# A graph layer on one core: the signs of the adjacency turned by transposing DMA transfers in fp8 pairs, and VectorE's steps ordered by semaphores in place of drains

## What was changed

The sign is written in fp8, with the column `u` and the column `2048 + u` of a tile side by side, so that a pair of them is a two-byte element. One transposing DMA transfer from SyncE turns the 128x2048 pairs of a tile into `maskT` with the pair kept together; TensorE's transposes and ScalarE's copies of them are gone, and `maskT` now holds the signs themselves. All readers of `maskT` (the products, and `weigh` in the second stage) take every second byte. The second PSUM half that the transposes used holds a second buffer for `find_first`. The comparison of `sign_sum` is replaced by a pass of ScalarE over each mask tile in the second stage (`find_below`), and the field of the keys that it needed is dropped (keys of 9 columns in place of 10). VectorE's drains in the first stage are replaced by waits on two semaphores, `listing` and `merging`, that each step increments, and its steps are ordered anew.

```diff
-    KW = FIELDS + 2
+    KW = FIELDS + 1
+    TC = T // 2
...
+        sign_pairs = arena[:, 2 * N:2 * N + N // 2].bitcast(BF16).rearrange("p (b u) -> p b u", b=2)
+        mask_pairs = arena[:, 3 * N:3 * N + N // 2].bitcast(BF16).rearrange("p (b c i) -> p b c i", b=2, c=TC)
...
SyncE
             for t in range(T):
+                b = t % 2
+                sp.wait_ge(sign_ready, t + 1)
+                if t >= 2:
+                    sp.wait_ge(mask_stored[b], 16 * (t // 2))
+                    sp.wait_ge(key_ready, t - 1)
+                sp.dma_start_transpose(mask_pairs[:, b], sign_pairs[:, b]).then_inc(turned[b], 16)
                 if t + 2 < T:
-                    sp.wait_ge(sign_ready, t + 1)
-                    sp.dma_start(adj_t[:, t % 2], adj_tiles[t + 2]).then_inc(adj_in[t % 2], 16)
+                    sp.dma_start(adj_t[:, b], adj_tiles[t + 2]).then_inc(adj_in[b], 16)
+                sp.wait_ge(turned[b], 16 * (t // 2 + 1))
+                sp.dma_start(maskT_rows[t], maskT[:, b]).then_inc(mask_stored[b], 16)
...
-                sp.wait_ge(T_copied, CT * (t + 1))
-                sp.dma_start(maskT_rows[t], maskT[:, t % 2]).then_inc(mask_stored[t % 2], 16)
                 if t >= 2:
                     tell_landed(t - 2)
...
ScalarE
-                act.activation(sign[:, t % 2], adj_t[:, t % 2], ACT.Sign, accum_out=sign_sum[:, t:t + 1]).then_inc(sign_ready, 1)
+                    act.wait_ge(turned[t % 2], 16 * (t // 2))
+                act.activation(sign[:, t % 2].rearrange("p u h -> p h u"), adj_t[:, t % 2].rearrange("p (h u) -> p h u", h=2),
+                               ACT.Sign, saturate=False).then_inc(sign_ready, 1)
...
+            def find_below(s):
+                act.wait_ge(M_in[s % 2], 16 * (s // 2 + 1))
+                for i in range(SB):
+                    if s or i:
+                        act.wait_ge(below_known, SB * s + i)
+                    act.activation(below[:], M[:, s % 2, i].rearrange("p c r h -> p (c r h)"), ACT.Relu, scale=-1.0, saturate=False,
+                                   accum_out=below_sum[:, SB * s + i:SB * s + i + 1]).then_inc(below_known, 1)
...
TensorE
             def find_first(t, k):
                 n = CT * t + k
-                pe.wait_ge(T_copied, n + 1)
-                if n:
-                    pe.wait_ge(Q_copied, n)
+                if k == 0:
+                    pe.wait_ge(turned[t % 2], 16 * (t // 2 + 1))
+                if n >= 2:
+                    pe.wait_ge(Q_copied, n - 1)
...
VectorE
+            def wait_list(t, step):
+                dve.wait_ge(listing, len(LIST) * t + LIST.index(step) + 1)
...
+            def find_more(t):
+                wait_list(t, "left")
+                V.max(found[:, TOP:SLOTS], cand[:]).then_inc(listing, 1)
...
             def tile(t):
...
                 collect(t, 0)
+                if of >= 1:
+                    moments(of - 1)
                 find_most(t)
-                dve.drain()
                 if of >= 0:
                     merge(of, 0)
-                drop_most()
-                dve.drain()
+                drop_most(t)
                 collect(t, 1)
-                find_more()
+                find_more(t)
                 count_rows(t)
-                dve.drain()
                 if of >= 0:
                     merge(of, 1)
-                top_bit(SLOTS, 0)
-                dve.drain()
+                top_bit(t)
                 collect(t, 2)
-                second_of_group()
-                dve.drain()
+                second_of_group(t)
...
-                                       lam[:, j:j + 1], M[:, s % 2, :, j, :], ALU.max, ALU.mult).then_inc(w_ready, 1)
+                                       lam[:, j:j + 1], M[:, s % 2, :, j % TC, :, j // TC], ALU.max, ALU.mult).then_inc(w_ready, 1)
```

More of the change, by code:

```diff
@@ L69, in gnn_layers @@
         h_rows = h_ext[0:N]
-        maskT_rows = nc.dram_tensor("maskT_rows", [T, P, T, P], FP8, kind="Internal").ap()
+        maskT_rows = nc.dram_tensor("maskT_rows", [T, P, TC, P, 2], FP8, kind="Internal").ap()
         arena = sb("arena", [P, 4 * N])
@@ L85, in gnn_layers @@
         adj_t = arena[:, 0:2 * N].bitcast(I32).rearrange("p (b j) -> p b j", b=2)
-        sign = arena[:, 2 * N:3 * N].bitcast(BF16).rearrange("p (b j) -> p b j", b=2)
-        maskT = arena[:, 3 * N:3 * N + N // 2].bitcast(FP8).rearrange("p (b s i) -> p b s i", b=2, s=T)
+        sign = arena[:, 2 * N:2 * N + N // 2].bitcast(FP8).rearrange("p (b u h) -> p b u h", b=2, h=2)
+        maskT = arena[:, 3 * N:3 * N + N // 2].bitcast(FP8).rearrange("p (b c i h) -> p b c i h", b=2, c=TC, h=2)
         first = arena[:, 3 * N + N // 2:4 * N].bitcast(FP8).rearrange("p (b s i) -> p b s i", b=2, s=T)
-        M = arena[:].bitcast(FP8).rearrange("p (b i s r) -> p b i s r", b=2, i=SB, s=T)
+        sign_pairs = arena[:, 2 * N:2 * N + N // 2].bitcast(BF16).rearrange("p (b u) -> p b u", b=2)
+        mask_pairs = arena[:, 3 * N:3 * N + N // 2].bitcast(BF16).rearrange("p (b c i) -> p b c i", b=2, c=TC)
+        M = arena[:].bitcast(FP8).rearrange("p (b i c r h) -> p b i c r h", b=2, i=SB, c=TC, h=2)
         h_sb = r_all[:].rearrange("p (t d) -> p t d", t=T)
@@ L106, in gnn_layers @@
         zero_row = sb("zero_row", [P, 1])
-        counts = sb("counts", [P, T, 2])
+        counts = sb("counts", [P, T])
         n_empty = sb("n_empty", [P, T])
-        sign_sum = sb("sign_sum", [P, T])
+        below = sb("below", [P, N], FP8)
+        below_sum = sb("below_sum", [P, T])
         n_most = sb("n_most", [1, 1])
@@ L166, in gnn_layers @@
         psB = ps("psB", [P, 2048])
-        p_T = [psA[:, 512 * i:512 * (i + 1)].bitcast(BF16) for i in range(2)]
-        p_Q = psA[:, 1024:2048]
+        p_Q = [psA[:, 1024 * i:1024 * (i + 1)] for i in range(2)]
         p_G = [psB[:, 512 * i:512 * (i + 1)] for i in range(2)]
@@ L195, in gnn_layers @@
         sign_ready = sem("sign_ready")
-        T_ready = sem("T_ready")
-        T_copied = sem("T_copied")
+        turned = [sem(f"turned{b}") for b in range(2)]
         mask_stored = [sem(f"mask_stored{b}") for b in range(2)]
@@ L203, in gnn_layers @@
         most_turned = sem("most_turned")
+        listing = sem("listing")
+        merging = sem("merging")
         slots_known = sem("slots_known")
@@ L234, in gnn_layers @@
         lost_sum = sem("lost_sum")
+        below_known = sem("below_known")
         redo_known = sem("redo_known")
@@ L264, in gnn_layers @@
         out_blocks = out.rearrange("(s q p) d -> s p q d", q=SB, p=P)
-        mask_blocks = maskT_rows.rearrange("(s i) p j r -> s p i (j r)", i=SB)
+        mask_blocks = maskT_rows.rearrange("(s i) p c r h -> s p i (c r h)", i=SB)
         h_chunks = h_rows.rearrange("(c r) d -> c (r d)", r=T)
@@ L313, in _ @@
                     sp.wait_ge(w_ready, T * (s + 1))
+                    sp.wait_ge(below_known, SB * (s + 1))
                     load_masks(s + 2)
@@ L383, in _ @@
             pool.memset(pack_b[:, 0, FIELDS:KW], 1.0).then_inc(consts, 1)
-            pool.memset(pack_b[:, 1, FIELDS + 1:KW], -1.0).then_inc(consts, 1)
+            pool.memset(pack_b[:, 1, FIELDS:KW], -1.0).then_inc(consts, 1)
             pool.wait_ge(h_stored, 16 * XC)
@@ L423, in take_sign @@
                 if t >= 2:
-                    act.wait_ge(T_ready, CT * (t - 1))
-                act.activation(sign[:, t % 2], adj_t[:, t % 2], ACT.Sign, accum_out=sign_sum[:, t:t + 1]).then_inc(sign_ready, 1)
[L427 to L432, removed]
+                    act.wait_ge(turned[t % 2], 16 * (t // 2))
+                act.activation(sign[:, t % 2].rearrange("p u h -> p h u"), adj_t[:, t % 2].rearrange("p (h u) -> p h u", h=2),
+                               ACT.Sign, saturate=False).then_inc(sign_ready, 1)
             def take_Q(t, k):
@@ L437, in take_Q @@
                 act.wait_ge(Q_ready, CT * t + k + 1)
-                act.activation(first[:, t % 2, k * TS:(k + 1) * TS, :], p_Q, ACT.Relu, saturate=False).then_inc(Q_copied, 1)
+                act.activation(first[:, t % 2, k * TS:(k + 1) * TS, :], p_Q[k % 2], ACT.Relu, saturate=False).then_inc(Q_copied, 1)
             def zero(t):
@@ L527, in _ @@
             relu_x(2)
-            take_T(0, 0)
-            take_T(0, 1)
             relu_x(3)
[L531 to L536, removed]
+            for k in range(CT):
+                take_Q(0, k)
             act.wait_ge(WT_ready, 1)
@@ L554, in _ @@
                     copy_Wh(g - 2)
-                if more:
-                    take_T(t + 1, 2)
-                    take_Q(t + 1, 1)
                 if q == 0 and g >= 2:
@@ L561, in _ @@
                     take_sign(t + 2)
+                if more:
+                    take_Q(t + 1, 1)
                 if q == 1 and g >= 2:
@@ L564, in _ @@
                 if more:
-                    take_T(t + 1, 3)
                     take_Q(t + 1, 2)
@@ L596, in take_high @@
```

(191 more changed lines are left out.)

10 lines of the change are left out of this document (1 added, 9 removed).

## What the kernel has to compute

```python
# x [4096,128] f32; adj [4096,4096] int32, 0/1, a one with probability 1/256; W [128,128]; a [256,1]
h = maximum(layernorm(x), 0)
# for each row of adj: per feature, the largest h of its neighbours (0 if it has none)
x = x + max_over_neighbours(h, adj)
h = maximum(layernorm(x), 0)
Wh = h @ W
e = leaky_relu(Wh @ a[:128] + (Wh @ a[128:]).T, 0.2)
att = softmax(where(adj > 0, e, -9e15), axis=1)
x = x + elu(att @ Wh)
```

## The kernel as it stood

| what | value |
|---|---|
| time, median of 3 runs | 810.45 us (808.0 to 811.34) |
| profiled execution, its own time | 804.54 us |
| its span | 802.8 us |
| TensorE busy | 654.0 us (81%) |
| VectorE busy | 621.9 us (77%) |
| ScalarE busy | 473.4 us (59%) |
| GpSimd busy | 386.4 us (48%) |
| busy from 260 to 360 us: TensorE, VectorE, ScalarE, GpSimd | 83.05, 84.83, 87.90, 69.90 us |
| busy from 650 to 803 us: the same | 130.91, 107.67, 13.90, 18.86 us |

### Its profile

How to read it: one execution, slowest core, us unless ns; L and a number is a source line. 1 busy time by engine, 2 the same in 40 slices (tenths; PEclk the granted TensorE clock), 3 DMA queues, 4 the chain that set the end, 5 groups by cost and what they waited for, 6 DMA issues and landing times.

```text
span 802.8 us, 21823 instructions
## 1 busy us (share of the span) xinstructions
PE 654.0 (81%) x8727; PEld 578.1 (72%) x8727; DVE 621.9 (77%) x1602; ACT 473.4 (59%) x565; POOL 386.4 (48%) x379
## 2 busy tenths in 40 slices
PE   0478887889779889869889789569997997998993
PEld 0366776667567668658668667458997997998993
DVE  6646887787878998868898987698659768867873
ACT  4889888689878999978889889533102002002001
POOL 4006777776677676777666776653004004004000
PEclk9999999799989999989999999879999999999997
DMA  9744756654755665755574752751024014000001
GB/s 323 235 157 167 281 187 216 239 214 175 266 193 198 249 227 188 267 192 198 208 269 177 275 209 67 280 211 50 1 69 169 1 33 187 19 2 1 27 1 29
DMA packets 36819, 129.53 MB, mean 161 GB/s; under 512 B 6752, under 2 KB 19296, under 8 KB 32624
## 3 DMA queue, kind: packets, MB, share of 16 engines
q1 hardware_dynamic: 22288, 104.99, 35.0%
q0 software_dynamic: 10272, 21.06, 8.2%
q10 hardware_dynamic: 4160, 2.10, 0.9%
HBM read 107.09 MB, written 21.04 MB: 160 GB/s over the span
## 4 chain that ended last, share of the span: by engine, by line
PE 32%; DVE 19%; issue 19%; POOL 16%; DMA 5%; ACT 4%; POOLq 2%; DVEq 2%; ACTq 0%; SPq 0%
POOL G L389 16%; PE psB L806 11%; PE psA L806 11%; DVE weights L1150 6%; DVE acc L933 5%; DMA G<-h_rows,idx 5%; PE psB L698 4%; DVE acc L1001 3%; PE psA L669 1%; POOLq L404 1%; PE psA L659 1%; ACT arena L425 1%; PE psB L681 1%; ACT r_all L452 1%; PE psB L686 1%
## 5 line engine op out<-in xcount | busy, mean ns | idle before, releaser
L389 POOL DMA_INDIRECT G<-h_rows,idx x321 | 349.8, 1090 | 185.1 <-issue 184.2
L698 PE MATMUL psB<-h,arena 128*128 128x128 bf16 x3072 | 223.1, 224 | 73.0 <-DVE acc L933 71.1
L698 PEld LDWEIGHTS psB<-h,arena 128*128 128x128 fp8e4 x3072 | 188.5, 101 | 112.5 <-DVE acc L933 93.0
L1150 DVE SCALAR_TENSOR_TENSOR weights<-r_all,lam,arena 128x1024 f32<-128x1024 f32 x128 | 178.8, 1429 | 38.3 <-PE psA L806 20.1
L933 DVE TENSOR_TENSOR acc<-acc,psB 128x512 f32<-128x512 f32 x224 | 154.1, 688 | 26.2 <-PE psB L698 10.4
L438 ACT ACTIVATE arena<-psA 128x1024 fp8e4<-128x1024 f32 x128 | 131.0, 1024 | 33.3 <-PE psA L669 32.8
L432 ACT ACTIVATE arena<-psA 128x1024 fp8e4<-128x1024 bf16 x128 | 130.1, 1024 | 29.5 <-PE psA L659 28.3
L806 PE MATMUL psA<-Whg,weights 128*128 128x129 f32 x1024 | 119.2, 278 | 10.8 <-DVE weights L1150 10.8
L806 PEld LDWEIGHTS psA<-Whg,weights 128*128 128x128 f32 x1024 | 117.7, 195 | 12.6 <-issue 10.7
L1001 DVE TENSOR_TENSOR acc<-acc,G 128x512 f32<-128x512 f32 x128 | 89.1, 696 | 48.4 <-SPq L286 39.0
L806 PE MATMUL psB<-Whg,weights 128*128 128x129 f32 x1024 | 115.9, 275 | 8.3 <-DVE weights L1150 8.3
(11 more groups left out here) (137 smaller groups left out, 545.4 us busy)
## 6 DMA issues: line engine op xcount, KB each, us to landing
arena<-in_adj SPq DMA_DIRECT2D x32, 2048.0 KB
maskT_rows<-arena SPq DMA_DIRECT2D x32, 512.0 KB
arena<-maskT_rows SPq DMA_DIRECT2D x4, 4096.0 KB, 14.2
G<-h_rows,idx POOLq DMA_INDIRECT x321
x_sb<-in_x SPq DMA_DIRECT2D x4, 512.0 KB, 6.0
h_rows<-r_all ACTq DMA_DIRECT2D x4, 512.0 KB, 5.9
out<-h SPq DMA_DIRECT2D x3, 512.0 KB, 3.2
out<-h SPq DMA_DIRECT2D x2, 256.0 KB, 2.3
```

The source lines that it names most:

```text
L389: pool.indirect_dma_start(G[:, b, k, :], None, h_ext, bass.IndirectOffsetOnAxis(ap=idx[:, b, k:k + 1], axis=0), bounds_check=N + P - 1, oo ...
L698: last = pe.matmul(p_G[c % 2][:, s * P:(s + 1) * P], first[:, t % 2, j, :], h3[:, j, part, :], start=part == 0, stop=part == 2)
L1150: V.scalar_tensor_tensor(weights[:, n % WB, :].rearrange("p (i r) -> p i r", i=SB), r_all[:, SP_ROWS * s:SP_ROWS * (s + 1)].rearrange("p ( ...
```

## A guess before measuring

A first-stage loop over two tiles was taken to set the pace: 16.0 + 4.8 + 1.6 + 9.8 = 32.2 us against 28.4. 30 tiles by 1.9 us gave +57, taken as +42: 852 us, range 808 to 900.

## Measured

The kernel now needs 11.5% more time.

The kernel takes 903.07 us (median of 4 runs, 897.0 to 907.71) where the one before takes 809.23 us in the same comparison: ratio 1.1151, 95% interval 1.1087 to 1.1215. The direction was forecast, the size was not: 852 us was predicted, with 900 as the upper end. The profiled execution has a span of 904.2 us, 101.4 more than before.

A forecast was written before the change was run, and what follows sets the result against it.

The forecast's parts named there:

- a stretch taken as unchanged: First stage, from a list's publication over its gathers to SyncE's issue behind their landing: 16.0 us before and after.
- The loop, and that it decides: First stage: a loop over two tiles sets the pace, 28.4 us before the change and 32.2 after.
- The transfer, sized at 4.8 us: First stage: the next tile's 512 KB transposing transfer, issued behind old rows' landing, adds its whole latency to the loop.
- The products behind it, sized at 1.6 us with the collect's start: First stage: 0.5 us of TensorE's products, added to 1.1 us from SyncE's issue to the second collect.
- The drains, sized at 1.5 us a loop: First stage, second collect to publication: removing VectorE's drains saves some 1.5 us of gaps in 11.3, leaving 9.8.
- The discount from +57 to +42 us: First stage: added time over 30 tiles cut from +57 to +42 us, as part may hide where tiles have fewer gathers.

The follow-up runs named there:

- both edits: The changed kernel with SyncE announcing landed rows one transfer later and VectorE's variance put back right behind the moments: 810.88 us, ratio 1.0034.

## Review

### Why the prediction had the direction right and the size wrong

**What failed: the size of the added time.** The prediction put the transfer into the right loop and added 3.8 us for two tiles (28.4 to 32.2). The traces give 7.02 (30.33 to 37.35). Of the 3.2 us between them, 2.45 are the transfer and the products behind it, both sized too low, 0.5 the drains, sized too high, and 0.26 a stretch taken as unchanged. Over 15.5 pairs of tiles that is 50 us, and a discount of 15 us was taken off on top.

**The main cause.** The changed kernel is 94 us slower (903.07 against 809.23) because the transposing transfer of each tile is issued behind SyncE's wait for the rows of an older tile, and TensorE needs its result at once. So the latency of the transfer, and the products behind it, stand in the loop that goes from one published list over its gathers and their landing to the list two tiles later. In the means of the traces, the stretch from SyncE's issue to VectorE's second `collect` (the step that folds in a tile's second group of rows) grew from 1.25 to 9.00 us for two tiles (6.01 for the transfer, 2.99 behind it), and two tiles from 30.33 to 37.35 us. The proof is a run: with nothing changed but SyncE's order, so that the landing is announced behind the next transfer instead of ahead of it, the kernel took 823.08 us. 80 us come back with the same 32 transfers in it.

**The loop, and that it decides: right.** The prediction laid the loop out from one pass in the trace of before, with 14.2 us a tile (the mean over 12 passes is 15.2), put the transfer into it, and called ScalarE's and TensorE's saved work worthless since neither holds the loop. ScalarE's wait on TensorE's first products, 132.7 us from 160 to 460 us, shows what became of that saving.

**The transfer, sized at 4.8 us: low by 1.2.** It measured 6.01 us from issue to the first product in the even tiles, where it counts; from issue to landing the 32 transfers took 4.3 to 6.7 us. The bounds of 3.2 to 6.0 came from plain transfers of 512 KB, and the value taken lay in their middle. What it missed is that the transfers that count run beside gathers: the 15 that had gather packets in flight beside them landed in 5.1 to 6.7 us (median 5.7), the 17 that had none in 4.3 to 6.1 (median 4.4). The Trainium skill, in Advanced Engine Details and Errata, section X-Bar Transpose (TRN2), says that transposing DMA transfers on this chip are as fast as regular ones. This trace has latencies of single transfers and no rate, so it doesn't test that: 5.2 us here, within the 3.2 and 6.1 us of the plain ones of 512 KB in the same kernel, which go between SBUF and DRAM. With SyncE's order changed, the plain store of a mask, 512 KB too, landed in 3.0 us (median).

**The products behind it, sized at 1.6 us with the collect's start: low by 1.4.** They took 2.99. After 10.5 us without work TensorE came back at half its clock:

```profile
303.00:306.50 3.50, 3.13 (x16) 2.71 (x17) 0.00 (x0) 1.38 (x2) 1.99 (x2) 0.50 1.01 412
```

This is the row of windows for 303 to 306.5 us of the changed kernel (us, busy time and count of TensorE, its weight load, VectorE, ScalarE and GpSimd, granted clock, DMA share, GB/s): a clock of 0.50 is the lower level, 1.2 GHz. `find_first` took 1.04 us there where it took 0.59 at the full clock, and `make_Wh` (the product with `W` for the second stage), which stands between it and the awaited rows in one tile of four, took 1.92 us from 304.19 where it took 1.05. The tiles with `make_Wh` had 3.5 to 4.1 us behind the transfer, the others 2.3 to 2.4. So the lower clock makes each wait dearer, within the 2.99 us. That it is no main cause of its own is seen in the run with SyncE's order changed: its mean over the span was 0.898 there, hardly above the 0.877 of the changed kernel and well below the 0.962 of before, and 80 us were back all the same.

**The drains, sized at 1.5 us a loop: high by 0.5.** From the second collect to the publication the time fell from 11.21 to 10.21 us. With VectorE's part alone in the kernel before, it fell to 10.81, so that the drains' own share is smaller still; the rest came where TensorE and ScalarE no longer turn the signs.

**The new order of VectorE's steps: overlooked.** The prediction spoke only of what the drains cost, and put the new order at nothing. The variance of four tiles now comes behind the publication, and ScalarE waits for it with the zeroing of the gather buffer and the last copy for the next tile queued behind. Put back next to the moments, the time fell from 903.07 to 888.67 us, and from 823.08 to 810.88 us with SyncE's order changed as well. That is 12 to 14 us of the loss.

**The discount from +57 to +42 us: wrong.** The prediction took 15 us off because the transfer would hide in some tiles. It does hide, nearly whole, in every other tile, and gains nothing there: the loop spans two tiles, so what counts is that one of the two pays in full. 7.02 us for two tiles by 15.5 pairs is 109 us, and the stage measured +114.3. Outside the stage 12.9 us came back, which makes the +101.4 us of the profiled execution.

**VectorE's part alone: harmless.** In the kernel before, with the signs still turned by TensorE, it gave 801.25 us against 807.26, so the loss belongs to the transfers and their place. Between that run and the one with SyncE's order changed, 22 us are left, and no run takes them apart. The traces show three differences.

- The 2048 KB load of `adj` was moved ahead of SyncE's wait together with the transfer. From the start of the last gather of a list to SyncE's announcement it took 3.6 us before and 6.1 with the order changed (means of tiles 2 to 27), and VectorE's merge waited 44.6 us for rows from 160 to 460 us, against 19.4. In these stretches packets of that load (16384 bytes each) held 0.54 of the 16 DMA engines' time, where they held 0.00 before; packets of the transposing transfers held 0.03. So the late rows point to the load more than to the transfers.
- Gather packets of 4096 bytes that start while a transposing transfer runs took 0.31 us in that run, the others 0.21.
- TensorE's granted clock was 0.83 to 0.88 in the four stretches of 100 us from 60 to 460 us, against 0.91 to 0.98 with VectorE's part alone.

A kernel that moves the transfer ahead of the wait and leaves the load behind it would tell the first from the others; it wasn't run.

### What to carry to other kernels

A queue that waits in program order is part of the data path: before a transfer is put on it, ask what the wait ahead of it is for, and move that wait behind the issue if the transfer doesn't need it (here 80 us by moving one call). Then look at what else moved with it: here a load of 2048 KB came to run beside the last gathers. When a loop spans two steps, a latency hidden in one of them is not half hidden; sum the whole loop. When steps are reordered on one engine, follow each result to the engine that waits for it in order, and to what queues behind it there (here 12 to 14 us for the place of one short instruction).

### What the runs showed of the hardware

- A DMA transfer that turns 128x2048 two-byte elements from SBUF to SBUF (512 KB) landed 4.3 to 6.7 us after its issue in the changed kernel, in packets of 256 bytes (65,536 of them and 1,024 of 4 bytes for 32 transfers); SyncE itself was occupied for 1.7 to 3.9 us by the issue of one, where a plain load of 2048 KB took 0.33 us in the kernel before.
- The products and the weights, reading every second byte of fp8 pairs, were no slower: `find_first` 0.59 us at the full clock as before, VectorE's weights 1421 ns against 1429, ScalarE's sign into pairs 3613 ns, against 3617 where it wrote bf16 in a row.
- A gather's packet of 4096 bytes took longer when it started while such a transfer ran: 0.31 us against 0.21 with SyncE's order changed, 0.33 against 0.22 with both edits. In the kernel before it took 0.20.
